# Two sets of buffers for the experts' rows, the first head's loads in parts, and the first maximum's place inside the store loop

**Profile.** How to read it: one execution, slowest core, us unless ns; L and a number is a source line. 1 busy time by engine, 2 the same in 40 slices (tenths; PEclk the granted TensorE clock), 3 DMA queues, 4 the chain that set the end, 5 groups by cost and what they waited for, 6 DMA issues and landing times. The chain is left out here.

```text
span 4344.1 us, 88211 instructions
## 1 busy us (share of the span) xinstructions
PE 4017.8 (92%) x34676; PEld 1883.7 (43%) x34676; DVE 3251.8 (75%) x4059; ACT 2706.4 (62%) x5251; POOL 435.5 (10%) x793
## 2 busy tenths in 40 slices
PE   7789999999999976999999567999999999998898
PEld 5323333333333346788888332333333333333565
DVE  6789999999999835222222477999999999993998
ACT  4368888888888840333333225888888888885111
POOL 4000000000000000111111420000000000000000
PEclk9789999999999995999999788999999999999999
DMA  3311111111111020555555331111111111101000
GB/s 108 101 50 38 35 43 36 38 41 33 42 39 34 23 66 30 215 196 197 195 197 196 93 120 47 36 45 37 40 44 34 44 42 35 46 21 54 10 13 16
DMA packets 171178, 296.64 MB, mean 68 GB/s; under 512 B 74467, under 2 KB 126646, under 8 KB 165334
## 3 DMA queue, kind: packets, MB, share of 16 engines
q1 hardware_dynamic: 156118, 155.55, 12.2%
q0 software_dynamic: 14720, 136.33, 8.8%
HBM read 238.66 MB, written 52.30 MB: 67 GB/s over the span
## 5 line engine op out<-in xcount | busy, mean ns | idle before, releaser
L1115 DVE TENSOR_REDUCE A_tile_max<-A_ps_max 128x1 f32<-128x1024 f32 x1024 | 1204.7, 1218 | 125.6 <-PE A_ps_max L926 96.4
L1115 DVE TENSOR_REDUCE B_tile_max<-B_ps_max 128x1 f32<-128x1024 f32 x1024 | 1204.6, 1218 | 124.9 <-PE B_ps_max L926 98.1
L1093 ACT ACTIVATE B_probs<-B_ps_s 128x512 f32<-128x512 f32 x2048 | 1110.2, 596 | 200.0 <-PE B_ps_s L944 178.1
L1093 ACT ACTIVATE A_probs<-A_ps_s 128x512 f32<-128x512 f32 x2048 | 1110.2, 596 | 199.7 <-PE A_ps_s L944 177.8
L944 PE MATMUL B_ps_s<-B_q_rows,B_k_rows 105*32 105x512 bf16 x8192 | 628.6, 382 | 17.8 <-ACT B_probs L1093 10.3
L944 PE MATMUL A_ps_s<-A_q_rows,A_k_rows 99*32 99x512 bf16 x8192 | 628.6, 382 | 16.8 <-ACT A_probs L1093 10.3
L958 PE MATMUL B_ps_o<-B_probs,B_v_ones 128*32 128x512 f32 x4096 | 533.1, 595 | 10.1 <-ACT B_out_t L1099 6.9
L958 PE MATMUL A_ps_o<-A_probs,A_v_ones 128*32 128x512 f32 x4096 | 533.1, 595 | 10.1 <-ACT A_out_t L1099 7.3
L1760 DVE SCALAR_TENSOR_TENSOR Me_prod<-Me_ps_h,Me_wts,Me_gated 128x256 f32<-128x256 f32 (+3 forms) x301 | 130.6, 438 | 523.4 <-ACT Me_gated L1730 505.3
L924 PE MATMUL B_ps_max<-B_k_rows,B_q_rows 54*128 54x512 bf16 x1024 | 397.2, 433 | 37.5 <-DVE B_tile_max L1115 34.6
L924 PE MATMUL A_ps_max<-A_k_rows,A_q_rows 48*128 48x512 bf16 x1024 | 400.4, 437 | 30.8 <-DVE A_tile_max L1115 25.5
(11 more groups left out here) (339 smaller groups left out, 3410.8 us busy)
## 6 DMA issues: line engine op xcount, KB each, us to landing
A_q_rows<-A_parts_q SPq DMA_DIRECT2D x128, 64.0 KB
A_k_rows<-A_parts_k SPq DMA_DIRECT2D x64, 128.0 KB
A_spread<-A_all_inv SPq DMA_DIRECT2D x128, 64.0 KB, 2.0
B_q_rows<-B_parts_q SPq DMA_DIRECT2D x128, 64.0 KB
B_k_rows<-B_parts_k SPq DMA_DIRECT2D x64, 128.0 KB
B_spread<-B_all_inv SPq DMA_DIRECT2D x128, 64.0 KB, 2.0
M_slot_out<-Me_outs SPq DMA_DIRECT2D x28, 256.0 KB
A_parts_q<-A_low_half SPq DMA_DIRECT2D x24, 256.0 KB, 2.6
```

The lines of the kernel that those rows point to most:

```text
L1093: nc.scalar.activation(probs[:, n % PROBS, :], ps_s[bank_turn(h, n) % 3][:], ACT.Exp, scale=scale).then_inc(exp_done, 1)
L1115: nc.vector.tensor_reduce(tile_max[:, h.slot % 2, n // QB, n % QB // MW:n % QB // MW + 1], ps_max[p % 2][:].rearrange("p a n -> p (a n)"), ...
```

**Timings so far.**

- median of 3 runs: 4344.9 us
- the profiled execution: 4345.83 us, span 4344.1 us
- TensorE busy: 4017.8 us (92%)
- VectorE busy: 3251.8 us (75%)
- ScalarE busy: 2706.4 us (62%)
- GpSimd busy: 435.5 us (10%)
- mean granted TensorE clock: 0.954
- first attention's prologue, to its first score matmul: ends at 249.53 us
- second attention's first gather issue: 2415.41 us
- second attention's first score matmul: 2652.01 us

**Task.**

```python
h = tok(x)                                   # 4096 token rows of 256
h = h + attn0(layernorm(h))                  # 16 heads of 16; keys and values from a latent of 64
h = h + experts(layernorm(h))                # 8 experts, each token the sum of its best 2, weighted
h = h + attn1(layernorm(h))                  # 16 heads of 16, with a bias slope * (j - i)
h = h + fp4_mlp(layernorm(h))

def attn1(x):                                # x: (2, 2048, 256)
    q, k, v = x @ Wq.T, x @ Wk.T, x @ Wv.T   # split into heads
    score = q @ k.T / SCALE + bias           # SCALE = 16 ** -0.5
    return softmax(score) @ v, joined, @ Wp.T + bp
```

**Change tried.** The gathers alternate between two sets of four buffers, with two index buffers and two semaphores; the second set lies in `low_half[2]` and `out_n[1]`. The first head's loads for the maxima are issued in two parts, the queries by the sync engine before the fifth chunk's stores and the keys by ScalarE, on its own DMA queue, behind its copy of the sixth chunk's turned rows. The rest of the first head's loads follows the fifth chunk's stores; the second head's loads for the maxima follow the sixth chunk's stores, the rest of them the last stores. The first maximum is placed between the last chunk's store of queries and its store of keys. Both attention layers run this code; the gathers are in the second alone.

```diff
@@ buffers
-            which = sb("which", [128, CHUNK * 2], I32)
-            got = [(q_rows[2], k_rows[2])[s // 2][:].bitcast(F32)[:, s % 2 * 512:s % 2 * 512 + 512
-                                                                 ].rearrange("p (k d) -> p k d", k=2) for s in range(CHUNK)]
+            which = [sb(f"which{c}", [128, CHUNK * 2], I32) for c in range(2)]
+            homes = [(t[:].bitcast(F32), at) for t, at in ((q_rows[2], 0), (q_rows[2], 512), (k_rows[2], 0), (k_rows[2], 512),
+                                                           (low_half[2], 0), (low_half[2], 512), (low_half[2], 1024))]
+            homes.append((out_n[1][:], 0))
+            got = [t[:, at:at + 512].rearrange("p (k d) -> p k d", k=2) for t, at in homes]
-            gathered = sem("gathered", lasting=True)
+            gathered = [sem(f"gathered{c}", lasting=True) for c in range(2)]
@@ loads, now functions of an engine
+        def load_queries(eng, h):
+            D = HEAD_DIM
+            for rows, at in ((q_rows[h.slot], 0), (low_half[h.slot][:, 0:SEQ], 64)):
+                for first, copies, part in ((0, 2, 0), (2 * D, 1, 1)):
+                    eng.dma_start(rows[at + first:at + first + copies * D, :],
+                                  parts_q[part, bass.ds(h.n, 1), :, :].to_broadcast([copies, D, SEQ])).then_inc(loaded_max[h.slot], 16)
...
+        def load_keys(eng, h):
+            D = HEAD_DIM
+            k, k_low = k_rows[h.slot], low_half[h.slot][:, SEQ:].rearrange("p (a n) -> p a n", n=512)
+            odd_blocks = lambda x: x.rearrange("d (m t n) -> d m t n", t=2, n=512)[:, :, 1, :]
+            for at, first, last in ((0, 0, 2), (2 * D, 0, 1)):
+                eng.dma_start(k[at:at + (last - first) * D, :], keys_of(h, first, last)).then_inc(loaded_max[h.slot], 16)
+            for at, part in ((64, 0), (64 + D, 1), (64 + 2 * D, 0)):
+                eng.dma_start(k_low[at:at + D, :, :], odd_blocks(parts_k[part, h.n])).then_inc(loaded_max[h.slot], 16)
...
             def load(h):
...
+                load_queries(sp, h)
+                load_keys(sp, h)
+                load_rest(h)
...
@@ sync engine, prologue
             for n in range(CHUNKS):
                 if n == CH:
-                    for x in range(2):
-                        sp.wait_ge(stored[x], 48 * CH)
-                    load(Head(0, 0))
-                for x in range(2):
-                    store(x, n)
+                    sp.wait_ge(stored[0], 48 * CH)
+                    load_queries(sp, Head(0, 0))
+                store(0, n)
+                if n == CHUNKS - 1:
+                    place_max(Head(0, 0))
+                store(1, n)
                 if n == CH:
-                    load(Head(0, 1))
+                    load_rest(Head(0, 0))
+                if n == CH + 1:
+                    load_queries(sp, Head(0, 1))
+                    load_keys(sp, Head(0, 1))
+            load_rest(Head(0, 1))
             for x in range(2):
                 sp.wait_ge(stored[x], 48 * CHUNKS)
             sp.wait_ge(rows_normed, CHUNKS)
             load(Head(0, 2))
-            place_max(Head(0, 0))
@@ GpSimd
             def gather(n):
-                pool.wait_ge(added_share, n * CHUNK * 2)
-                nc.gpsimd.tensor_copy(which[:], slots[:, n * CHUNK:(n + 1) * CHUNK, :].rearrange("p a k -> p (a k)"))
+                if n >= 2:
+                    pool.wait_ge(added_share, (n - 1) * CHUNK * 2)
+                nc.gpsimd.tensor_copy(which[n % 2][:], slots[:, n * CHUNK:(n + 1) * CHUNK, :].rearrange("p a k -> p (a k)"))
                 pool.drain()
                 for s in range(CHUNK):
                     for k in range(2):
-                        nc.gpsimd.indirect_dma_start(got[s][:, k, :], None, slot_out, bass.IndirectOffsetOnAxis(
-                            ap=which[:, s * 2 + k:s * 2 + k + 1], axis=0)).then_inc(gathered, 16)
+                        nc.gpsimd.indirect_dma_start(got[n % 2 * CHUNK + s][:, k, :], None, slot_out, bass.IndirectOffsetOnAxis(
+                            ap=which[n % 2][:, s * 2 + k:s * 2 + k + 1], axis=0)).then_inc(gathered[n % 2], 16)
...
             if shares:
                 gather(0)
+                gather(1)
...
             if shares:
-                for n in range(1, CHUNKS):
+                for n in range(2, CHUNKS):
                     gather(n)
@@ ScalarE, between its copy of the turned rows and its copy of the keys
+                if n == CH:
+                    act.wait_ge(stored[1], 48 * CH)
+                    load_keys(act, Head(0, 0))
                 copy_out_qk(1, n)
@@ VectorE, add_shares
-                dve.wait_ge(gathered, (n + 1) * CHUNK * 32)
+                dve.wait_ge(gathered[n % 2], (n // 2 + 1) * CHUNK * 32)
...
-                        nc.vector.scalar_tensor_tensor(row(t), got[s][:, k, :], weight[:, t:t + 1, k], row(t), ALU.mult, ALU.add
+                        nc.vector.scalar_tensor_tensor(row(t), got[n % 2 * CHUNK + s][:, k, :], weight[:, t:t + 1, k], row(t), ALU.mult, ALU.add
```

More of the change, by code:

```diff
@@ L642, in early, with keys_of @@
             return Head(0, p // NM), p % NM // 2, p % 2
+        def keys_of(h, first, last):
+            return parts_k[first:last, bass.ds(h.n, 1), :, :].rearrange("c a d n -> c (a d) n")
+        def load_queries(eng, h):
[4 more added lines that the diff above has]
+                                  parts_q[part, bass.ds(h.n, 1), :, :].to_broadcast([copies, D, SEQ])).then_inc(loaded_max[h.slot], 16)
+                if bias_rows:
+                    eng.dma_start(rows[at + KX:at + KX_ALL, :], bias_rows[0][bass.ds(h.n, 1), :, :].rearrange("a d n -> (a d) n")
+                                  ).then_inc(loaded_max[h.slot], 16)
+        def load_keys(eng, h):
[6 more added lines that the diff above has]
+                eng.dma_start(k_low[at:at + D, :, :], odd_blocks(parts_k[part, h.n])).then_inc(loaded_max[h.slot], 16)
+            if bias_rows:
+                eng.dma_start(k[KX:KX_ALL, :], bias_rows[1][h.n]).then_inc(loaded_max[h.slot], 16)
+                eng.dma_start(k_low[64 + KX:64 + KX_ALL, :, :], odd_blocks(bias_rows[1][h.n])).then_inc(loaded_max[h.slot], 16)
         @block.sync
@@ L653, in load, with load_rest @@
             def load(h):
[L656 to L684, removed]
+                load_queries(sp, h)
+                load_keys(sp, h)
+                load_rest(h)
+            def load_rest(h):
+                q, k, D = q_rows[h.slot], k_rows[h.slot], HEAD_DIM
                 if h.n < 4:
@@ L687, in load @@
                 for at, part in ((KX_ALL, 1), (KX_ALL + D, 0), (KX_ALL + 2 * D, 2)):
-                    sp.dma_start(q[at:at + D, :], rows_of(parts_q, part, 1)).then_inc(loaded[h.slot], 16)
+                    sp.dma_start(q[at:at + D, :], parts_q[part, bass.ds(h.n, 1), :, :].to_broadcast([1, D, SEQ])
+                                 ).then_inc(loaded[h.slot], 16)
                 for at, first, last in ((KX_ALL, 1, 3), (KX_ALL + 2 * D, 0, 1)):
-                    sp.dma_start(k[at:at + (last - first) * D, :], keys_of(first, last)).then_inc(loaded[h.slot], 16)
+                    sp.dma_start(k[at:at + (last - first) * D, :], keys_of(h, first, last)).then_inc(loaded[h.slot], 16)
             def place_max(h):
@@ L1234, in _ @@
                 maxima(early_pairs(n, 3))
+                if latent:
+                    keep_values(n)
                 if n < CHUNKS - 2:
                     norm_rows(n + 2)
-                if latent:
-                    keep_values(n)
             maxima(late_pairs())
```

**Estimate beforehand.** VectorE was taken to set the pace in both attention layers' prologues, waiting for gathers between chunks. Savings of 27 + 7 + 6 + 4 = 44 us from 4344.9 gave about 4301 us, between 4288 and 4320 us.

**Effect.** The edit saved 1.1% of the run time.

The changed kernel takes 4299.2 us (median of four runs, 4296.44 to 4300.9) against 4345.26 us for the kernel before (four runs): 46.1 us less, a ratio of 0.9894 with a 95% interval of 0.9877 to 0.9911. Forecast were 4301 us.

What follows compares the result with a forecast made beforehand.

Steps and rivals of the forecast that it cites:

- Second layer, overlap, net 27 us: Second attention layer's prologue: two buffer sets overlap gathers with additions, removing most of VectorE's gather waits; net 27 us.
- a gather of 13.0 us under VectorE's 14.2 us of work: Second layer's prologue: a 13.0 us gather, copy to last issue, fits under VectorE's 14.2 us of own work per chunk.
- the second wait: Second layer: the second gather follows the first at once, saving about 5 us of a wait of some 8 us.
- ScalarE's key issue, 5 us, and 3 us of delay: ScalarE issuing the first head's keys takes an estimated 5 us and delays the key copies by perhaps 3 us.
- Hand-over from the last maxima to the first scores: Before the first scores: moving the first maximum's place ahead removes TensorE's idle time, 7 us second layer, 6 us first.
- First layer, loads, 4 us: First layer: starting first-head loads apart and storing fourth-chunk queries sooner gives about 4 us of TensorE's 4.80 us wait.
- The sum, 44 us: Both attention prologues: 27 + 7 + 6 + 4 = 44 us saved, all on the path, head loop untouched.
- The strongest way to a slower kernel: Gathers held by landing and descriptor work, period 20 us; place and ScalarE's issue delay too: about 4355 us; slower 0.02.

**Why the prediction was right in sum, and where its steps were off.**

The main cause is the overlap of the experts' gathers with VectorE's additions in the second attention layer. With one set of gather buffers put back into the changed kernel it took 4320.6 us against 4299.2 us, and VectorE's waits for gathered rows went from 24.7 back to 50.5 us. In the kernel before, the two sets alone brought 17.1 us of the 46.1 us. The rest came with the other edits: put back alone into the changed kernel, the old place of the first maximum (behind the third head's loads) cost 18.1 us, and the first two heads' loads, each as a whole at its old place, cost 10.6 us.

**Second layer, overlap, net 27 us.** The second layer's prologue, from its first addition to its first score, fell from 225.1 to 193.9 us. The prediction said that all gather waits go but the first and part of the second, about 30 us, less 3 us for ScalarE's issues. The waits fell by 23.7 us, from 48.4 to 24.7 us. Here the step failed that put a gather of 13.0 us under VectorE's 14.2 us of work. A gather took 14.85 us (index copies at 2453.52, 2468.36 and 2483.24 us), because once gathers follow one another the copy of the indices and the drain behind it cost 4 to 6 us and not the 1.6 us of the kernel before, where the rows had always landed by then. For the same reason the second wait lost 3.3 us and not the 5 us forecast. With the indices copied once for all gathers, chunks took 14.15 to 14.5 us, the second wait was 2.3 us, and the kernel took 4292.2 us, 6 to 7 us less. A smaller part is a collision that the sum put at nothing: the first head's queries, now loaded ahead of the fifth chunk's stores, run beside a gather, and VectorE waited 2.7 us for its rows, with 0.7 us where the loads were put back.

**ScalarE's key issue, 5 us, and 3 us of delay.** No row stood behind either figure. The issues took 5.3 us. The 3 us were charged to the second layer, where VectorE waited for nothing behind them, as its own additions had been held up. They were paid in the first layer, where the prediction charged nothing: VectorE waited 4.7 us for the key copy, with 1.7 us where ScalarE issued none.

**Hand-over from the last maxima to the first scores, 7 us in the second layer and 6 us in the first.** This step held: the idle times of 7.48 and 6.54 us ahead of the first scores are gone. With only the first maximum's place put back behind the third head's loads they were 10.32 and 9.01 us and the kernel took 18.1 us more than the changed one, so that within this kernel the edit is worth more than the gaps of before.

**First layer, loads, 4 us.** The prediction took TensorE's wait of 4.80 us for the first head's loads as what there was to gain. That wait went, and came back as 6.12 us with the loads put back. But 4 us was too low, and a cause was missing. The first layer's prologue fell from 167.8 to 150.5 us; beyond the hand-over it gained 17.3 - 6.5 = 10.8 us. Putting the loads back cost it 7.3 us, since ScalarE's wait for the fifth chunk's store, 13.2 us before and 5.7 us in the changed kernel, came back too (14.6 us), and VectorE waited behind it. Putting back the order of keeping the values and normalising the rows cost 4.8 us, an edit that the prediction doesn't mention: it frees a PSUM bank 1.3 us sooner in each of three chunks and 0.8 us sooner in a fourth. In timed runs that order made 1.6 us, within their scatter, so its worth rests on the profile.

**The sum, 44 us.** That the time of 4299.2 us lies 1.8 us from the 4301 us forecast is in part luck, because two errors met: the second prologue gave 31.2 us where 34 us were forecast, the first 17.3 us where 10 us were. The three other stretches changed by -0.6, +2.1 and -2.4 us. Together that is 49.4 us in the profiled execution, which was 2.8 us faster than the median of its kernel; the medians lie 46.1 us apart.

**The parts don't add.** Undone one at a time, they lengthen the second prologue by 23.0 us (sets), 13.3 us (place) and 4.9 us (loads), 41.2 us in sum, while together they shortened it by 31.2 us. Each removes a wait that another would leave: with two sets alone in the kernel before, 7.6 us of the 26.3 us by which the gather waits fell come back as waits for the first maxima and for a query copy. The strongest way to a slower kernel, gathers held by the landing of their rows so that a chunk stays at 20 us, didn't happen, though the drain showed a piece of it.

**What to carry to other kernels.**

When a producer gets a second buffer, cost its turn in the new order: a step that was free because everything had landed, like a drain ahead of the next issue, can wait for the work that now is in flight. After an overlap look at what the freed engine reaches next, here the first maxima's loads, and move that forward in the same change; then look at what the moved loads run beside, here a gather. And read the whole diff, down to a swap of two lines: here one freed a PSUM bank sooner and paid in each of the four chunks where TensorE waited for it.

**What the runs showed of the hardware.**

- GpSimd's copy of the indices with the drain behind it, with indirect DMAs under way, lasted as long as they did. The next issue began 1.07 us behind VectorE's release in the changed kernel, at 2457.48 and 2504.13 us, with 3.60 and 5.68 us between copy and issue; with all rows landed, in the kernel before, 1.44 us lay there. Without copies and drains between the gathers most issues followed one another at 1.25 us. That it is the drain and not the copy was not tried apart.
- The end of an indirect DMA's row on GpSimd isn't the landing: the last issue ended at 2453.52 us and VectorE was released at 2456.41 us, 2.9 us later. The Trainium skill, Perfetto Trace Analysis, section "DMA Instruction — SWDGE (GPSIMD)", says that the profiler's end is the moment when the last descriptor is generated and not when the data has moved; the trace agrees.
- A few of GpSimd's issues take up to 1.66 us where most take 0.95 us. In the changed kernel all five of 1.65 or 1.66 us begin 0.4 us into a subtraction of one SBUF tile from another on VectorE: one at 2479.09 us took 1.65 us beside the subtraction at 2478.70 us (1.23 us). The Trainium skill, SBUF — State Buffer, section "Terms", says that VectorE and GpSimd arbitrate for a shared port pair with an exclusive lock; these rows agree with it, but no run took the subtractions away to show it.
